# Graph attention on one core: the first block gathers rows of x and projects them on chip, beside the making of the K and V table; ScalarE codes the edges

## The edit

The sources of block 0 are loaded first, and GpSimd gathers the rows of x of its 28 tiles (`x_first`, 512 B a row) while the table is made. TensorE turns each tile (`turn_first`), ScalarE copies it, TensorE projects it by the same weights (`project_first`), and VectorE adds the bias into block 0's place in `kv_buf` (`stage_first`). From `kv_table` GpSimd gathers blocks 1 and later. The coding of the edges goes from GpSimd to three activations of ScalarE, put among the stores of the table, as d, |d - 32| and (|d - 32| - 16) squared; the nodes' columns are changed to match. `codes` is set to one by VectorE. SyncE loads the first x blocks and the first codes before the table is done.

```diff
@@ -81,6 +83,9 @@
     HALVES = [(j, h) for j, group in enumerate(GROUPS) for h in range(-(-group[1] // 2))]
+    FIRST_HALVES = [(g, h) for g in range(GS[0]) for h in range(2)]
+    assert all(t1 - t0 == QUAD for t0, t1 in STEP[0]) and NB >= 4 and len(GROUPS) >= KNOWN
     HALVES_TO = [sum(1 for j, _ in HALVES if j < k) for k in range(len(GROUPS) + 1)]
@@ -119,6 +124,8 @@
         terms_t = sb("terms_t", [P, EPAIRS // EGROUPS * P])
+        x_first = sb("x_first", [P, T, D])
+        xt_first = sb("xt_first", [P, 2, QUAD * P])
         src_i = sb("src_i", [P, NT], I32)
@@ -174,18 +182,17 @@
         xt = in_kv(P, 1, 0, NR)
-        row_i = in_kv(ROWS, 0, 0, ROW + 1).bitcast(I32)
-        row_sq = in_kv(ROWS, 0, 8, ROW)
-        CODE_HOME = (16, 28)
+        row_i = in_kv(ROWS, 0, 20, ROW + 1).bitcast(I32)
+        CODE_HOME = (8, 20)
         row_code = kv_buf[0:ROWS, 0, CODE_HOME[0]:CODE_HOME[1], :].rearrange("p a b -> p (a b)").bitcast(BF16)[:, 0:KNOWN * ROW].rearrange(
...
         chk_f = chk[:, NT + 1:2 * NT + 1]
-        row_first = run_max[0:ROWS, 1:2]
+        row_less = run_max[0:ROWS, 13:15]
         dst_i = neg_rel[:, :].bitcast(I32)
         ends_dst = in_kv(ENDS, 2, 24, SEQ + 1).bitcast(I32)
-        ends_far = in_kv(ENDS, 1, 25, SEQ)
+        ends_far = wv[0:ENDS, 0, :, :].rearrange("p t d -> p (t d)")[:, 0:SEQ]
         bias_bc = weight[:, :, :].rearrange("p a n -> p (a n)")[:, 0:KV]
@@ -378,24 +388,15 @@
         def _(sync):
+            sync.dma_start(src_i[:, 0:T], src_blk[:, 0:T]).then_inc(s_srcfirst, 16)
             for k, (lo, hi) in enumerate(XCHUNKS):
...
                     sync.dma_start(row_i, dst_row).then_inc(s_row, 16)
-            sync.dma_start(src_i[:, :], src_blk).then_inc(s_src, 16)
+            sync.dma_start(src_i[:, T:NT], src_blk[:, T:NT]).then_inc(s_src, 16)
             sync.dma_start(ends_dst, dst_seq).then_inc(s_endsdst, 16)
-            for i in range(STAGES):
-                sync.wait_ge(s_table[i], TABLE_DONE[i])
-            sync.dma_start(chk_i, dst_chk).then_inc(s_chk, 16)
-            sync.wait_ge(s_rowcode, ROWCODE["rest"])
+            sync.wait_ge(s_rowcode, ROWCODE["squares"])
             sync.dma_start(code_table.rearrange("k (r e) -> r k e", e=ROW), row_code).then_inc(s_codetable, 16)
-            sync.dma_start(dst_i[:, :], dst_blk).then_inc(s_dst, 16)
-            sync.wait_ge(s_far, FAR_OF_ENDS["scaled"])
-            sync.dma_start(far_table, ends_far).then_inc(s_fartable, 16)
-            sync.wait_ge(s_setup, SETUP["codes"])
-            sync.wait_ge(s_codetable, 16)
-            sync.wait_ge(s_fartable, 16)
@@ -415,6 +416,21 @@
+            sync.wait_ge(s_win, WIN["last"])
+            for b in range(min(XAHEAD, NB)):
+                load_x(b)
+            sync.wait_ge(s_const, CONST["codes"])
+            sync.wait_ge(s_codetable, 16)
+            load_codes(0)
+            for i in range(STAGES):
+                sync.wait_ge(s_table[i], TABLE_DONE[i])
+            sync.dma_start(chk_i, dst_chk).then_inc(s_chk, 16)
+            sync.dma_start(dst_i[:, :], dst_blk).then_inc(s_dst, 16)
+            sync.wait_ge(s_far, FAR_OF_ENDS["scaled"])
+            sync.dma_start(far_table, ends_far).then_inc(s_fartable, 16)
+            sync.wait_ge(s_fartable, 16)
             def load_edges(b):
@@ -483,23 +499,8 @@
                                pattern=[[-1, P]], channel_multiplier=1).then_inc(s_setup, 1)
-            pool.wait_ge(s_nodecode, NODECODE["columns"])
-            pool.memset(codes[:, :, :], 1.0).then_inc(s_setup, 1)
-            pool.wait_ge(s_row, 16)
-            pool.tensor_copy(row_first, row_i[:, ROW:ROW + 1]).then_inc(s_rowcode, 1)
-            pool.wait_ge(s_rowcode, ROWCODE["first"])
-            pool.tensor_scalar(row_code[:, 0, :], row_i[:, 0:ROW], row_first, None, ALU.subtract).then_inc(s_rowcode, 1)
-            pool.wait_ge(s_rowcode, ROWCODE["rel"])
-            pool.tensor_tensor(row_sq, row_code[:, 0, :], row_code[:, 0, :], ALU.mult)
-            pool.tensor_tensor(row_code[:, 1, :], row_code[:, 0, :], row_code[:, 0, :], ALU.mult).then_inc(s_rowcode, 1)
-            pool.wait_ge(s_rowcode, ROWCODE["squares"])
-            pool.tensor_tensor(row_code[:, 2, :], row_sq, row_code[:, 1, :], ALU.subtract).then_inc(s_rowcode, 1)
             def gather(b):
                 for g, (t0, t1) in enumerate(STEP[b]):
-                    if b == 0 and t0 < CODE_HOME[1] and t1 > CODE_HOME[0]:
-                        pool.wait_ge(s_codetable, 16)
                     if b >= NBUF:
@@ -509,15 +510,22 @@
+            pool.wait_ge(s_srcfirst, 16)
+            for g, (t0, t1) in enumerate(STEP[0]):
+                for t in range(t0, t1):
+                    pool.indirect_dma_start(
+                        x_first[:, t, :], None, x_rows, bass.IndirectOffsetOnAxis(ap=src_i[:, t:t + 1], axis=0)
+                        ).then_inc(s_xfirst[g], 16)
             pool.wait_ge(s_src, 16)
...
                 pool.wait_ge(s_table[i], TABLE_DONE[i])
-            pool.wait_ge(s_rowcode, ROWCODE["rest"])
-            gather(0)
+            gather(1)
+            pool.wait_ge(s_fartable, 16)
+            gather(2)
             general = is_general(pool)
             with pool.If(general == 0):
-                pool.wait_ge(s_fartable, 16)
-                for b in range(1, NB):
+                for b in range(3, NB):
                     gather(b)
@@ -548,12 +556,35 @@
                     act.dma_start(be_col[at:at + H, :], be.rearrange("(h a) -> h a", a=1)).then_inc(s_wrest, 16)
+            act.preload_act_table_set("natural_log_exp_and_others")
+            act.wait_ge(s_row, 16)
+            for k in range(2):
+                one = act.activation(row_less[:, k:k + 1], row_i[:, ROW:ROW + 1], ACT.Identity, bias=less_c[0:ROWS, k:k + 1], scale=-1.0)
+            one.then_inc(s_rowcode, 1)
+            act.wait_ge(s_rowcode, ROWCODE["less"])
+            def code_edges(k):
+                if k == 0:
+                    act.activation(row_code[:, 0, :], row_i[:, 0:ROW], ACT.Identity, bias=row_less[:, 0:1]).then_inc(s_rowcode, 1)
+                if k == 1:
+                    act.activation(row_code[:, 1, :], row_i[:, 0:ROW], ACT.Abs, bias=row_less[:, 1:2]).then_inc(s_rowcode, 1)
+                if k == 2:
+                    act.wait_ge(s_rowcode, ROWCODE["middle"])
+                    act.activation(row_code[:, 2, :], row_code[:, 1, :], ACT.Square, bias=less_c[0:ROWS, 2:3]).then_inc(s_rowcode, 1)
             for j, (n, count, parts, shared) in enumerate(GROUPS):
+                code_edges(j)
                 act.wait_ge(s_staged, HALVES_TO[j + 1])
...
                     ).then_inc(s_table[j % STAGES], 16)
+            for g in range(GS[0]):
+                act.wait_ge(s_xturned, g + 1)
+                if g >= 2:
+                    act.wait_ge(s_pkv, len(HALVES) + 2 * (g - 1))
+                act.copy(xt_first[:, g % 2, :], ps_a[g % 2][:, 0:QUAD * P]).then_inc(s_xtcopied, 1)
@@ -679,11 +709,14 @@
             dve.memset(eps_c[:, :], LN_EPS)
+            for k, less in enumerate((0.0, -32.0, -16.0)):
+                dve.memset(less_c[:, k:k + 1], less)
             dve.memset(carried[:, :], 0.0)
...
             dve.memset(base_f[:, 0:1], 0.0).then_inc(s_const, 1)
+            dve.memset(codes[:, :, :].rearrange("p i e -> p (i e)").bitcast(F32), ONES_BF16).then_inc(s_const, 1)
             dve.wait_ge(s_setup, SETUP["iotas"])
@@ -696,14 +729,22 @@
                 own = slice(j * W, (j + 1) * W)
-                dve.tensor_scalar(node_col[own, j * KNOWN:j * KNOWN + 1], node_n[own, :], 2.0, None, ALU.mult)
-                dve.memset(node_col[own, j * KNOWN + 1:(j + 1) * KNOWN], -1.0)
-            dve.tensor_tensor(node_sq[:, :], node_n[:, :], node_n[:, :], ALU.mult)
-            dve.tensor_tensor(node_hi[:, :], node_n[:, :], node_n[:, :], ALU.mult).then_inc(s_nodecode, 1)
+                dve.tensor_scalar(node_col[own, j * KNOWN:j * KNOWN + 1], node_n[own, :], 2.0, -64.0, ALU.mult, ALU.add)
+                dve.memset(node_col[own, j * KNOWN + 1:j * KNOWN + 2], -32.0)
+                dve.memset(node_col[own, j * KNOWN + 2:(j + 1) * KNOWN], -1.0)
+            dve.tensor_scalar(node_sq[:, :], node_n[:, :], node_n[:, :], -1280.0, ALU.mult, ALU.add)
+            dve.tensor_scalar(node_hi[:, :], node_n[:, :], node_n[:, :], -1280.0, ALU.mult, ALU.add).then_inc(s_nodecode, 1)
             dve.wait_ge(s_nodecode, NODECODE["squares"])
...
+            dve.wait_ge(s_ends, 16)
+            dve.tensor_copy(base_f[:, 1:NH], ends_i[:, 1:NH])
+            dve.tensor_copy(last_f[:, :], ends_i[:, NH:2 * NH]).then_inc(s_win, 1)
+            dve.wait_ge(s_win, WIN["base"])
+            dve.tensor_copy(first_row[:, :], base_f[:, :])
+            dve.tensor_tensor(last_f[:, :], last_f[:, :], base_f[:, 0:NH], ALU.subtract).then_inc(s_win, 1)
+            dve.tensor_tensor(step_f[:, :], base_f[:, 1:NH + 1], base_f[:, 0:NH], ALU.subtract).then_inc(s_win, 1)
```

(79 more changed lines are left out.)

## The computation

```python
q = (x @ Wq + bq).reshape(n_nodes, 8, 16)
k = (x @ Wk + bk).reshape(n_nodes, 8, 16)
v = (x @ Wv + bv).reshape(n_nodes, 8, 16)
scores = jnp.sum(q[dst] * k[src], axis=-1) * 16 ** -0.5 + (edge_attr_64 @ We + be)
max_s = jax.ops.segment_max(scores, dst, num_segments=n_nodes)
e = jnp.exp(scores - max_s[dst])
denom = jax.ops.segment_sum(e, dst, num_segments=n_nodes) + 1e-10
probs = e / denom[dst]
weighted = (probs[:, :, None] * v[src]).reshape(n_edges, -1)
agg = jax.ops.segment_sum(weighted, dst, num_segments=n_nodes)
out = layernorm(x + agg @ Wo + bo)
```

## Baseline

| | before |
|---|---|
| median of 3 runs | 2612.98 us |
| the profiled execution | 2609.25 us, span 2607.4 us |
| TensorE matmul busy | 1395.8 us (54%) |
| VectorE busy | 1341.0 us (51%) |
| ScalarE busy | 420.9 us (16%) |
| GpSimd busy | 1521.0 us (58%), of it 1499.1 in 1564 gathers (L507) |
| chain that ended last | 37% another core or an unknown queue, 34% PE, 18% DVE, 8% issue |

### Profiler output for the unedited kernel

One profiled execution on the slowest core, in us unless ns is written; L12 is line 12 of the kernel. 1 busy time (PEld: TensorE's weight loads), 2 busy tenths in 40 slices (PEclk: granted clock), 3 DMA queues, 4 the chain that ended last, 5 costly groups with the idle time before them and its releaser, 6 DMA issues.

```text
span 2607.4 us, 30805 instructions
## 1 busy us (share of the span) xinstructions
PE 1395.8 (54%) x9699; PEld 933.4 (36%) x9699; DVE 1341.0 (51%) x3136; ACT 420.9 (16%) x1427; POOL 1521.0 (58%) x1578
## 2 busy tenths in 40 slices
PE   4145555455645464555555555546464545555557
PEld 3033333333433343333334333334343333333334
DVE  4045455554555554545555545555454545555556
ACT  0011111111111111111111111111111111111112
POOL 6735656566566566565556565656566665656540
PEclk7555666666667666666666666666566666566666
DMA  7423333333333333333333333333333333333320
GB/s 271 140 82 97 117 103 103 118 102 124 100 118 106 120 103 121 101 109 113 101 119 105 118 108 117 104 116 106 120 104 123 100 124 95 108 117 106 119 88 7
DMA packets 115466, 290.29 MB, mean 111 GB/s; under 512 B 45765, under 2 KB 53712, under 8 KB 108264
## 3 DMA queue, kind: packets, MB, share of 16 engines
q0 software_dynamic: 75072, 205.10, 26.3%
q1 hardware_dynamic: 37484, 76.52, 8.7%
q10 hardware_dynamic: 2748, 6.69, 0.7%
HBM read 276.52 MB, written 11.67 MB: 111 GB/s over the span
## 4 chain that ended last, share of the span: by engine, by line
another core or an unknown queue 37%; PE 34%; DVE 18%; issue 8%; ACT 2%; DMA 1%; SPq 0%; DVEq 0%; ACTq 0%
PE q_banks L1133 12%; PE ps_a L1170 7%; DVE prod L780 4%; DVE score L791 3%; PE ps_e L1145 2%; PE ps_t L1110 2%; PE ps_s L1191 2%; DVE wv L801 1%; PE ps_t L1116 1%; DVE run_fwd L843 1%; PE ps_a L1212 1%; PE ps_s L1197 1%; PE ps_a L1222 1%; DVE cand L837 1%
## 5 line engine op out<-in xcount | busy, mean ns | idle before, releaser
L507 POOL DMA_INDIRECT kv_buf<-kv_table,src_i x1564 | 1499.1, 959 | 1013.8 <-DVE wv L801 569.0
L1133 PE MATMUL q_banks<-q_blk,hots 64*128 64x128 f32 x3128 | 416.4, 405 | 537.3 <-issue 263.0
L1133 PEld LDWEIGHTS q_banks<-q_blk,hots 64*128 64x128 f32 x3128 | 319.4, 277 | 655.1 <-issue 635.0
L567 ACT ACTIVATE hots<-ps_t 128x512 f32<-128x512 f32 x377 | 225.1, 597 | 1972.9 <-PE ps_t L1116 960.8
L780 DVE TENSOR_TENSOR prod<-q_banks,kv_buf 128x512 f32<-128x512 f32 (+1 forms) x392 | 269.0, 686 | 410.8 <-remote 265.5
L801 DVE TENSOR_TENSOR wv<-kv_buf,ps_w 128x512 f32<-128x512 f32 (+1 forms) x392 | 265.6, 678 | 362.8 <-remote 334.8
L1170 PE MATMUL ps_a<-wv,hots 128*64 128x136 f32 x3128 | 376.5, 379 | 5.6 <-ACT wv L608 4.8
L1212 PE MATMUL ps_a<-sums_sb,carry_from 128*1 128x136 f32 x112 | 34.3, 409 | 542.2 <-DVE sums_sb L911 542.2
L791 DVE TENSOR_REDUCE score<-prod 128x32 f32<-128x512 f32 (+1 forms) x392 | 267.1, 681 | 7.9 <-issue 0.2
L1170 PEld LDWEIGHTS ps_a<-wv,hots 128*64 128x64 f32 x3128 | 239.9, 183 | 68.3 <-issue 51.2
L1212 PEld LDWEIGHTS ps_a<-sums_sb,carry_from 128*1 128x1 f32 x112 | 4.8, 81 | 564.1 <-DVE sums_sb L911 564.1
(11 more groups left out here) (141 smaller groups left out, 1337.5 us busy)
## 6 DMA issues: line engine op xcount, KB each, us to landing
edge_f<-in_edge_blk SPq DMA_DIRECT2D x55, 1024.0 KB
kv_buf<-kv_table,src_i POOLq DMA_INDIRECT x1564
kv_table<-kv_buf ACTq DMA_DIRECT2D x12, 512.0 KB, 4.4
xt_blk<-in_x_t SPq DMA_DIRECT2D x114, 32.0 KB
out<-y_out SPq DMA_DIRECT2D x114, 32.0 KB
kv_buf<-in_x_perm SPq DMA_DIRECT2D x5, 512.0 KB, 7.8
codes<-code_table SPq DMA_DIRECT2D x108, 10.5 KB
code_table<-kv_buf SPq DMA_DIRECT2D x1, 1344.0 KB
```

What stands on the lines that cost most here:

```text
L507: pool.indirect_dma_start(kv_buf[:, b % NBUF, t, :], None, kv_table, bass.IndirectOffsetOnAxis(ap=src_i[:, column:column + 1], axis=0)).th ...
L567: one = act.activation(hots[:, v % 2, :, :].rearrange("p k n -> p (k n)"), ps_t[:, :], ACT.Relu, bias=1.0)
L1133: one = pe.matmul(ps_q[j][:, k * D:(k + 1) * D], hots[own, (v - 1) % 2, 0, k * P:(k + 1) * P], q_blk[own, b % QBUF, :], start=True, stop=True)
```

## Forecast, written ahead of the run

The prediction took the first 150 us, a burst of 84 GpSimd gathers stalling every engine, as what the change acts on. 35 us saved less about 5 given back: 2613 - 30 = 2583; it predicted 2582 us, range 2545 to 2600.

## Timing with the edit

New time over old: 0.9965, so close to no change.

The median of 20 runs is 2607.91 us (2593.26 to 2622.43) against 2614.64 us (2603.03 to 2624.44) of the kernel before, in as many runs; the ratio is 0.9965, with a 95% interval of 0.9949 to 0.9981. The change makes the kernel faster by a third of a per cent, where more than one per cent was forecast.

What follows compares the result with a forecast made beforehand.

Steps and rivals of the forecast that it cites:

- the 35 us that the shorter train saved: Before the main loop: 28 of the burst's 84 gathers move beside the table's making, taking 28 x 1.25 = 35 us off the path.
- the reading that the engines stand because of the burst: At the loop's start: the stall is the burst's backlog before what every engine needs, not block 0's landing alone.
- The alternative in the prediction: At the loop's start: stall mainly block 0's own landing, so loop starts right after 56 us; total about 2540 us.
- I give back about 5 us: Before the loop opens: cost of more DMA traffic, ScalarE's coding ahead of table stores, and added transposes, projections and additions.
- what the prediction had just read off the loop: While gathers run, engines hardly move; ScalarE's copies wait 15.74 and 43.02 us, and the loop takes up pace at 152.34.
- the way to the slower side: Early gathers stall the table's making and DVE's set-up, costing more than 35 us: about 2630 us; chance of slower 0.06.
- the 15 to 24 us that were feared: Size of each stall early gathers might bring into the table's making; two or three would outweigh the 35 us gained.
- the loop's start was taken to move with the train's end: After the burst: it ends near 112 us and the loop runs from about 122, with each later block untouched.

## Looking back

### Why the prediction was right in direction and wrong in size

The forecast was 2582 us, in a range of 2545 to 2600 and about 30 us below the kernel before; the measured median was 2607.91 us, 6.7 us below it (ratio 0.9965).

The main cause of the small gain: the 28 gathers of x, laid beside the table's making, held that making up. The table was first gathered from at 61.49 us instead of 36.51, 24.98 us later, and so most of the 35 us that the shorter train saved was given back ahead of it. With as many rows of x (its first 3584, not the sources') loaded plainly by SyncE, and all else of the change kept, the table was gathered from at 41.88 us and the kernel took 0.9849 of the time before (2585.38 us against 2627.39 in the same job), against 0.9965 for the change as it was made.

Right: that the train from the table shrinks from 84 gathers to 56, saving 28 x 1.25 = 35 us; the train of 84 ran from 36.51 to 142.47 us (start of its last gather) and the one of 56 from 61.49 to 132.94, 106.0 us against 71.5. Right too was the reading that the engines stand because of the burst and not because block 0's rows have not landed. With block 0 made on chip from plain loads, the loop still stood from VectorE's third multiplication by K at 84.24 us to the fourth at 122.11, while the train ran until 113.59; with that train's gathers 2.19 us apart instead of 1.25, the fourth started at 74.08. The alternative in the prediction, that the loop starts right after 56 us because block 0 no longer has to land, falls with this.

Wrong: the step "I give back about 5 us". It counted the added traffic, ScalarE's coding and the added work of the three engines, and for these it was well sized: without the indirect gathers the table was 41.88 - 36.51 = 5.4 us late, and the flag that opens the loop 57.33 - 51.00 = 6.3 us. (There VectorE's last addition for the table came at 30.45 us, earlier than the 31.66 of before, and the DMA share was 1.05 from 20 to 40 us, so it was the stores that came late.) It left out of the sum what the prediction had just read off the loop, that a burst of gathers holds every engine up, and named it only as the way to the slower side. With the gathers the table came 25.0 us late, not 5: VectorE's additions for it, 0.86 us apart where nothing holds them up, waited 2.86, 6.31, 9.11 and 7.01 us. The waits were shorter than the 15 to 24 us that were feared and added up to less than the 35 us saved, so the kernel did not become slower.

A smaller miss: the loop's start was taken to move with the train's end. The train ended 9.5 us earlier (142.47 to 132.94), but the longer train of before had let three slots of the loop through meanwhile and this one none, so VectorE's fourth multiplication moved by 6.9 us, from 155.23 to 148.34. The making of block 0 had itself come beside the train and was held up by it: the flag that opens the loop came at 96.68 us, against 51.00 before and 57.33 with plain loads of x.

What the hold-up goes by: rate. With the gathers of x 2.19 us apart, VectorE's last addition for the table came at 33.10 us, when 13 of them had been issued, against 57.65 at 1.25 us apart. With half of the rows in each gather, at nearly the same rate, the table was first gathered from at 64.68 us, so the number of rows and the bytes are not the measure. With 28 plain loads from GpSimd's own queue it was 43.80 us; whether close gathers of rows that lie together would hold the engines up as well was not tested. The rate that the other engines bear thus lies between one gather in 1.25 and one in 2.19 us, in these two stretches. A queue of something shared that fills while the train is close and empties after it would fit this, as VectorE's multiplications took up their pace 7 to 13 us after the last gather of every close train from the table in these runs; no run shows such a queue. What is shared was not found: the profile calls the waits "remote" or "issue". It is not DMA throughput, whose share was 0.57 from 20 to 40 us while the table stood, nor the gathers' own transfers: in the kernel before none of their packets moved after 145 us, and ScalarE's wait of 43.02 us ended at 152.34.

The Trainium skill, page "SBUF — State Buffer", section "SBUF: two separate sides", puts contention on the engines' side at the port pair that GpSimd and VectorE share. The trace does not bear it out as the cause here: ScalarE, which by that rule shares no port with GpSimd, stood 36.82 us beside the close train in the kernel with plain loads of x, until 108.77 us, though TensorE had finished the product that it waited for by 75.8; and in the kernel with paced gathers of x GpSimd added a memset of 0.97 us to every gather and the table stood early. The page "Runtime: NRT & Kernel Launch" of the Trainium skill, section "Instruction fetch mechanics", says that a taken branch to a page not at hand stalls the engine until it is fetched. The trace rules this out as what held the engines: no packet of the instruction queues moved from 82 to 155 us in the kernel before, where waits of 23 to 43 us began and ended, nor from 12 to 54 us in the changed kernel, where the table stood. Pacing the train alone also moved VectorE's fourth multiplication from 122.11 to 74.08 us with the branch untouched.

### What to carry to other kernels

"Beside" is only free if the two do not meet anywhere: before laying a GpSimd gather train beside other work, look in the profile at what the other engines do while such a train already runs, and put that hold-up into the sum. If it must run beside synchronised work, a plain load may be worth more than an earlier gather. A slower train freed the other engines here but was longer itself, and gained little over the kernel before in one run each: 2617.91 us against 2627.39 with the gathers of x paced, 2621.36 against 2626.34 with plain loads of x and the gathers from the table paced, where the close train had given 2585.38. An engine that waits for nothing the profile can name, while another one issues DMAs back to back, is a reason to pace the DMAs in an experiment.

### What the runs showed of the hardware that was not expected

- A close train of indirect gathers, one in 1.25 us, holds up VectorE, ScalarE and SyncE together, and TensorE with them, with waits of 3 to 43 us (SyncE issued its six loads of the first x blocks in 25.94 us beside the close gathers of x, in 7.41 us beside the paced ones, and in 8.03 us where they were plain loads); one gather in 2.19 us left the table's last addition at 33.10 us (31.66 with no gather beside it).
- Half the rows in a gather change its time by little: 0.90 us for 64 rows and 0.94 for 128; and the hold-up stays: the table was first gathered from at 64.68 us, and at 61.49 with whole gathers.
- GpSimd issues a plain load of 64 KB every 0.53 us (28 from 3.0 to 17.4 us). Beside such loads VectorE's additions for the table waited 4.04 us at most, for a store of the table, and ended at 35.75 us, against 31.66 in the kernel before.
- The first indirect gather at 2.98 us of the changed kernel took GpSimd 3.09 us, against 0.94 for the next; where the first one came at 36.51 us, in the kernel before, it took 1.32.
